# A merged stage of projection, experts and queries: where its norms and its last statistics stand

**Profile.** One profiled execution on the slowest core, in us unless ns is written; L12 is line 12 of the kernel. 1 busy time (PEld: TensorE's weight loads), 2 busy tenths in 40 slices (PEclk: granted clock), 3 DMA queues, 4 the chain that ended last, 5 costly groups with the idle time before them and its releaser, 6 DMA issues. The chain is left out here.

```text
span 1884.3 us, 38712 instructions
## 1 busy us (share of the span) xinstructions
PE 1693.5 (90%) x15103; PEld 692.7 (37%) x15103; DVE 1577.5 (84%) x2278; ACT 1378.4 (73%) x2666; POOL 318.9 (17%) x585
## 2 busy tenths in 40 slices
PE   7958989999999999998999999999989997788993
PEld 3512222332332233222322222222235555566772
DVE  3898999989989998887899999999758885667777
ACT  3706979889889988997899999999965554344443
POOL 0910011211121111101101010100014443300002
PEclk9957999999999999999999999999999999799995
DMA  4000000000000000200000000000020000000001
GB/s 131 1 1 1 2 1 1 2 1 2 2 2 2 1 2 2 91 2 1 2 2 2 2 2 1 2 1 2 1 80 1 1 1 1 1 1 1 1 1 45
DMA packets 12689, 18.63 MB, mean 10 GB/s; under 512 B 1856, under 2 KB 10560, under 8 KB 12256
## 3 DMA queue, kind: packets, MB, share of 16 engines
q1 hardware_dynamic: 11664, 14.78, 2.4%
q10 hardware_dynamic: 848, 1.38, 0.2%
HBM read 14.07 MB, written 2.10 MB: 9 GB/s over the span
## 5 line engine op out<-in xcount | busy, mean ns | idle before, releaser
L907 DVE TENSOR_REDUCE mxp<-ps_m 128x2 f32<-128x1024 f32 (+1 forms) x960 | 1088.9, 1187 | 93.5 <-PE ps_m L710 91.7
L842 ACT ACTIVATE work<-ps_s 128x512 f32<-128x512 f32 x1856 | 1010.7, 598 | 135.3 <-PE ps_s L723 87.4
L737 PE MATMUL ps_av<-work,vst 128*32 128x256 f32 x7424 | 596.8, 393 | 11.7 <-ACT avs L849 11.1
L710 PE MATMUL ps_m<-k_stack,qa 48*128 48x512 f16 (+1 forms) x2048 | 380.2, 369 | 24.1 <-DVE mxp L907 23.5
L723 PE MATMUL ps_s<-qb,k_stack 50*128 50x512 f16 x1856 | 366.0, 384 | 30.8 <-ACT work L842 24.9
L737 PEld LDWEIGHTS ps_av<-work,vst 128*32 128x32 f32 x7424 | 147.4, 108 | 347.2 <-ACT work L842 258.8
L723 PEld LDWEIGHTS ps_s<-qb,k_stack 50*128 50x128 f16 x1856 | 109.7, 93 | 424.3 <-ACT work L842 407.8
L710 PEld LDWEIGHTS ps_m<-k_stack,qa 48*128 48x128 f16 x2048 | 105.7, 95 | 66.8 <-DVE mxp L907 56.1
L568 POOL TENSOR_SCALAR mtmp<-negm 128x16 f32<-128x16 f32 x32 | 8.2, 255 | 531.4 <-DVE negm L912 531.2
L822 ACT COPY qb<-ps_s 128x1024 f16<-128x1024 f16 x32 | 32.6, 1018 | 48.2 <-PE ps_s L662 48.2
L2160 ACT CAST oph<-ops_p 128x512 f16<-128x512 f32 x64 | 30.9, 507 | 42.7 <-PE ops_p L2073 42.7
(11 more groups left out here) (394 smaller groups left out, 2082.1 us busy)
## 6 DMA issues: line engine op xcount, KB each, us to landing
x_res<-in_x SPq DMA_DIRECT2D x4, 512.0 KB, 13.7
w_experts<-in_w_experts SPq DMA_DIRECT2D x1, 2048.0 KB, 7.6
out<-x_res SPq DMA_DIRECT2D x8, 256.0 KB, 2.1
v_rows<-in_ctx_c SPq DMA_DIRECT2D x1, 1664.0 KB, 12.6
ctx_n<-in_ctx_n SPq DMA_DIRECT2D x1, 1248.0 KB, 7.5
work<-in_ctx_t SPq DMA_DIRECT2D x1, 784.0 KB, 10.9
w_qkv<-in_w_qkv ACTq DMA_DIRECT2D x1, 768.0 KB, 11.2
w_qkv<-in_w_qkv SPq DMA_DIRECT2D x1, 768.0 KB, 4.3
```

The source lines that it names most:

```text
L710: m = pe.matmul(ps_m[:, b, e, col:col + width], qa[n % 3][e * HALF:e * HALF + MAXROWS, j, a, :], STACKS[g][e * HALF:e * HALF + MAXROWS, gr ...
L737: m = pe.matmul(ps_av[32 * h:32 * h + 32, cols], vst[n % 2][:, t, h, :], pbuf[(tau[n] + t) % 2][:, h, cols], start=(t == 0 and half == 0), ...
L842: a.activation(pbuf[g % 2][:, h, :], ps_s[:, b, :], ACT.Exp, scale=factor).then_inc(s["exp"], 1)
L907: v.tensor_reduce(dst, src, AX.X, ALU.max).then_inc(s["mred"], 1)
```

**Old kernel.**

| | us |
|---|---|
| time, median of 3 (lowest to highest) | 1885.92 (1885.84 to 1888.4) |
| the profiled execution's own time | 1886.25 |
| its span | 1884.3 |
| PE (matmul) busy | 1693.5 (90%) |
| DVE busy | 1577.5 (84%) |
| ACT busy | 1378.4 (73%) |
| POOL busy | 318.9 (17%) |

**Task.**

```python
def _layernorm(x, axis=-1, eps=1e-05):
    m = jnp.mean(x, axis=axis, keepdims=True)
    v = jnp.var(x, axis=axis, keepdims=True)
    return (x - m) / jnp.sqrt(v + eps)
...
    return jnp.einsum('bld,ed->ble', out, Wo) + bo          # _L0_xattn_ref
...
    logits = jnp.einsum('bsd,ed->bse', x, gate_w)           # _L0_ffn_ref
    topk_vals, topk_idx = jax.lax.top_k(logits, TOP_K)
    topk_weights = jax.nn.softmax(topk_vals, axis=-1)
    one_hot = jax.nn.one_hot(topk_idx, N_EXPERTS, dtype=x.dtype)
    weights_full = jnp.einsum('bsk,bske->bse', topk_weights, one_hot)
    expert_out = jnp.einsum('bsd,edh->bseh', x, weight)
    out = jnp.einsum('bse,bseh->bsh', weights_full, expert_out)
...
    q = _norm_last(jax.nn.relu(q) + EPS)                    # _L1_attn_ref
    k = _norm_last(jax.nn.relu(k) + EPS)
    q = _norm_last(q ** FOCUS)
    k = _norm_last(k ** FOCUS)
    kv = jnp.einsum('bhnd,bhne->bhde', k, v)
...
    x = x + _L0_xattn_ref(_layernorm(x, axis=-1), ctx_768, ...)
    x = x + _L0_ffn_ref(_layernorm(x, axis=-1), ...)
    x = x + _L1_attn_ref(_layernorm(x, axis=-1), ...)
```

**Patch.** The groups of tiles of a norm are listed with the iteration that computes them. The expert norm has five groups (tiles 0-1, 2-5, 6-9, 10-13, 14-15, in the head and in iterations 0, 4, 8 and 10) in place of four (in the head and at 2, 6 and 10). The focused norm keeps its four groups, at 5, 9, 13 and 16 in place of 5, 9, 13 and 17. VectorE empties bank 0 ahead of the front half of a norm; the statistics stand ahead of the focused front, and the back halves behind the rectifier. In all iterations the residual of the output projection stands ahead of the second emptying of bank 0 in place of behind it. ScalarE empties bank 1 ahead of the square root. In iteration 16 the rectifier stands ahead of the last statistics.

```diff
-    LEAD, LAG, RING, LN = 6, 6, 4, 4
+    LEAD, LAG, RING = 6, 6, 4
+    EXPERT_NORMS = ((0, 2, None), (2, 6, 0), (6, 10, 4), (10, 14, 8), (14, 16, 10))
+    FOCUSED_NORMS = ((0, 4, 5), (4, 8, 9), (8, 12, 13), (12, 16, 16))
...
+        def norm_at(norms, n):
+            return next((g for g, (lo, hi, step) in enumerate(norms) if step == n), None)
...
         @block.scalar
...
-                if expert_norm(n) is not None:
-                    root(expert_norm(n), s["wvar"], s["wroot"])
-                if focused_norm(n) is not None:
-                    root(focused_norm(n), s["fvar"], s["froot"])
                 if n < T:
                     weigh(n, 1)
+                if norm_at(EXPERT_NORMS, n) is not None:
+                    root(EXPERT_NORMS, norm_at(EXPERT_NORMS, n), s["wvar"], s["wroot"])
+                if n < T and norm_at(FOCUSED_NORMS, n) is not None:
+                    root(FOCUSED_NORMS, norm_at(FOCUSED_NORMS, n), s["fvar"], s["froot"])
                 if n + 1 < T:
                     prepare(n + 1)
...
                 if f is not None:
                     value(f)
+                if n >= T and norm_at(FOCUSED_NORMS, n) is not None:
+                    root(FOCUSED_NORMS, norm_at(FOCUSED_NORMS, n), s["fvar"], s["froot"])
...
         @block.vector
...
-            for t in range(LN):
+            residual(0, 0)
+            residual(1, 1)
+            expert_norm_front(0)
+            residual(2, 2)
+            expert_norm_back(0)
+            for t in range(3, LEAD):
                 residual(t, t % 3)
-            norm_front(0, s["wstat"], s["wsum"], s["wvar"])
-            residual(4, 1)
-            norm_back(0, s["wsum"], s["wroot"], wrstd, wnmr, s["wrows"])
-            residual(5, 2)
             low(0)
             whole(mixture(0))
             for n in range(T + LAG):
...
-                if ge is not None:
-                    norm_front(ge, s["wstat"], s["wsum"], s["wvar"])
-                if gf is not None:
-                    norm_front(gf, s["stat"], s["fsum"], s["fvar"])
                 if n < T:
                     whole(accumulate(n, 0))
-                if ge is not None:
-                    norm_back(ge, s["wsum"], s["wroot"], wrstd, wnmr, s["wrows"])
-                if gf is not None:
-                    norm_back(gf, s["fsum"], s["froot"], frstd, fnmr, s["frows"])
-                if 0 <= n - 1 < T:
-                    statistics(n - 1)
-                if f is not None:
+                    if ge is not None:
+                        expert_norm_front(ge)
+                    if n >= 1:
+                        statistics(n - 1)
+                    if gf is not None:
+                        focused_norm_front(gf)
+                    if f is not None:
+                        relu(f)
+                    if ge is not None:
+                        expert_norm_back(ge)
+                    if gf is not None:
+                        focused_norm_back(gf)
+                    if n + 1 < T:
+                        low(n + 1)
+                    if f is not None:
+                        third(f)
+                    if t is not None:
+                        residual(t, 2)
+                    whole(accumulate(n, 2))
+                    if n + 1 < T:
+                        whole(mixture(n + 1))
+                else:
                     relu(f)
-                if n + 1 < T:
-                    low(n + 1)
-                if f is not None:
+                    if n == T:
+                        statistics(n - 1)
                     third(f)
-                if n < T:
-                    whole(accumulate(n, 2))
-                if t is not None:
-                    residual(t, 2)
-                if n + 1 < T:
-                    whole(mixture(n + 1))
+                    if gf is not None:
+                        focused_norm_front(gf)
+                        focused_norm_back(gf)
```

More of the change, by code:

```diff
@@ L1264, in projected, with norm_of @@
             return n + LEAD if n + LEAD < T else None
[L1266 to L1270, removed]
+        def norm_at(norms, n):
+            return next((g for g, (lo, hi, step) in enumerate(norms) if step == n), None)
+        def norm_of(norms, n):
+            return next((g for g, (lo, hi, step) in enumerate(norms) if lo == n), None)
         @block.sync
@@ L1469, in copy_pair, with root @@
                 e.copy(xo[c % 2][:, lo:hi, :], lane(c)[:, lo:hi, :]).then_inc(s["copied_wf"], 1)
-            def root(g, wait, done):
+            def root(norms, g, wait, done):
                 e.wait_ge(wait, g + 1)
-                cols = slice(g * LN, g * LN + LN)
+                cols = slice(norms[g][0], norms[g][1])
                 e.activation(tmp[:, 0, cols], tmp[:, 1, cols], ACT.Sqrt).then_inc(done, 1)
@@ L1478, in expert_rows @@
                     e.wait_ge(s["turned_e"], n - 1)
-                if n % LN == 0:
-                    e.wait_ge(s["wrows"], 2 * (n // LN) + 2)
+                if norm_of(EXPERT_NORMS, n) is not None:
+                    e.wait_ge(s["wrows"], 2 * norm_of(EXPERT_NORMS, n) + 2)
                 e.activation(xe[n % 2][:, :], x[:, n, :], ACT.Identity, bias=wnmr[:, n:n + 1], scale=wrstd[:, n:n + 1]).then_inc(s["xe"], 1)
@@ L1485, in focused_rows @@
                     e.wait_ge(s["turned_wf"], PAIRS + f - 2 + LAG + 1)
-                if f % LN == 0:
-                    e.wait_ge(s["frows"], 2 * (f // LN) + 2)
+                if norm_of(FOCUSED_NORMS, f) is not None:
+                    e.wait_ge(s["frows"], 2 * norm_of(FOCUSED_NORMS, f) + 2)
                 e.activation(xf[f % 2][:, :], x[:, f, :], ACT.Identity, bias=fnmr[:, f:f + 1], scale=frstd[:, f:f + 1]).then_inc(s["xf"], 1)
@@ L1525, in value @@
                 e.copy(v_ring[f % RING][:, :, 0:P], bank[2][:, 0:D].rearrange("p (j c) -> p j c", j=2)).then_inc(s["vout"], 1)
-            for c in range(PAIRS):
-                copy_pair(c, 0, 4)
-            root(0, s["wvar"], s["wroot"])
+            copy_pair(0, 0, 4)
+            copy_pair(1, 0, 4)
+            copy_pair(2, 0, 4)
+            root(EXPERT_NORMS, 0, s["wvar"], s["wroot"])
             expert_rows(0)
@@ L1569, in residual, with norm_front @@
                 v.bn_stats(st[:, t, :], x[:, t, :]).then_inc(s["wstat"], 1)
-            def norm_front(g, seen, chain, var):
-                cols = slice(g * LN, g * LN + LN)
-                v.wait_ge(seen, g * LN + LN)
+            def norm_front(norms, g, seen, chain, var):
+                cols = slice(norms[g][0], norms[g][1])
+                v.wait_ge(seen, norms[g][1])
                 c = Counted(v, chain, 5 * g)
@@ L1581, in norm_front, with norm_back @@
                 v.scalar_tensor_tensor(tmp[:, 1, cols], tmp[:, 0, cols], 0.25, tmp[:, 1, cols], ALU.mult, ALU.add).then_inc(var, 1)
-            def norm_back(g, chain, root, rstd, nmr, rows):
-                cols = slice(g * LN, g * LN + LN)
+            def norm_back(norms, g, chain, root, rstd, nmr, rows):
+                cols = slice(norms[g][0], norms[g][1])
                 v.tensor_tensor(nmr[:, cols], st[:, cols, 1], st[:, cols, 4], ALU.add).then_inc(chain, 1)
@@ L1671, in whole, with expert_norm_front, expert_norm_back, focused_norm_front @@
                     pass
-            for t in range(LN):
+            def expert_norm_front(g):
+                norm_front(EXPERT_NORMS, g, s["wstat"], s["wsum"], s["wvar"])
+            def expert_norm_back(g):
+                norm_back(EXPERT_NORMS, g, s["wsum"], s["wroot"], wrstd, wnmr, s["wrows"])
+            def focused_norm_front(g):
+                norm_front(FOCUSED_NORMS, g, s["stat"], s["fsum"], s["fvar"])
+            def focused_norm_back(g):
+                norm_back(FOCUSED_NORMS, g, s["fsum"], s["froot"], frstd, fnmr, s["frows"])
+            residual(0, 0)
[4 more added lines that the diff above has]
+            for t in range(3, LEAD):
                 residual(t, t % 3)
-            norm_front(0, s["wstat"], s["wsum"], s["wvar"])
-            residual(4, 1)
-            norm_back(0, s["wsum"], s["wroot"], wrstd, wnmr, s["wrows"])
-            residual(5, 2)
             low(0)
@@ L1681, in _ @@
             for n in range(T + LAG):
-                f, t, ge, gf = focused(n), projected(n), expert_norm(n), focused_norm(n)
-                if ge is not None:
-                    norm_front(ge, s["wstat"], s["wsum"], s["wvar"])
-                if gf is not None:
-                    norm_front(gf, s["stat"], s["fsum"], s["fvar"])
+                f, t, ge, gf = focused(n), projected(n), norm_at(EXPERT_NORMS, n), norm_at(FOCUSED_NORMS, n)
                 if n < T:
                     whole(accumulate(n, 0))
-                if ge is not None:
-                    norm_back(ge, s["wsum"], s["wroot"], wrstd, wnmr, s["wrows"])
-                if gf is not None:
-                    norm_back(gf, s["fsum"], s["froot"], frstd, fnmr, s["frows"])
-                if 0 <= n - 1 < T:
```

(18 more changed lines are left out.)

**Estimate beforehand.** It took VectorE and TensorE as nearly level before the queries, TensorE waiting for VectorE's residual with them. Terms +2.4 +2.6 -2.9 +0.6 -1.2 -1.1 sum to +0.4 us: 1886.3 us, no change, range 1883.4 to 1889.0.

**Effect.** The kernel needs nearly the same time, 0.21% less.

The kernel after takes 1882.89 us (median of 17 executions, 1881.28 to 1884.33), the kernel before, measured beside it, 1887.05 us (17 executions, 1885.24 to 1888.4). The ratio is 0.9979, 95% interval 0.9971 to 0.9986: 4.2 us less, faster by just over 0.2%. Forecast were 1886.3 us and no change, range 1883.4 to 1889.0.

A forecast was written before the change was run, and what follows sets the result against it.

The forecast's parts named there:

- Iterations 0 to 5, before the queries: Stage before the queries start: norms cost +2.4 us and VectorE's wait for the projection +2.6 us.
- VectorE's wait at the residual: Iterations 1, 2 and 3: VectorE waits 0.9 us in each for the projection's product, +2.6 us together.
- The term for the norms: Before the queries: norms at 0, 4, 5 instead of 2, 5, about 1.4 us each, and later table loads, +2.4 us.
- the norms' term: Norms' added cost: +2.4 us before the queries; with queries +0.6 us from back halves and late table loads.
- Iterations with queries: Four iterations with queries gain 2.9 us by the residual; norms at 8, 9 and 10 take back 0.6 us.
- The residual's mechanism: With queries, TensorE no longer waits 0.66 us (1.07 in iteration 6) for the residual before the values: -2.9 us.
- Head: Start of the stage: the norm over two tiles ends VectorE's idle 1.03 us before its first `low`, -1.2 us.
- Tail: End of the stage: last statistics, waiting 2.91 us for GpSimd, no longer hold up a ready rectifier, -1.1 us.
- The strongest way to the other side: Before iteration 6, norms and residual's wait hide in slack: about 1881.5 us; faster by over 0.2% had chance 0.10.

**Why the prediction was wrong.**

**The main cause of the outcome.** The kernel is 4.2 us faster (ratio 0.9979, 0.9971 to 0.9986), and the trace puts 3.12 us of it in the changed stage, with the largest share in the iterations that have queries: from the mixture of tile 6 to that of tile 15 it takes 88.96 us instead of 92.82 us. There the residual of the projection, which TensorE needs before the values, now stands ahead of VectorE's second emptying of bank 0. With that one thing undone the stretch takes 92.02 us. It needs the new order of a norm's work beside it: the residual's new place alone, put into the kernel before, brought 1.06 us (91.76 us) and no measurable time, since in the iterations with a norm VectorE itself was late. With the whole new order and the norms left in those same iterations the stretch took 88.83 us. Of that order it is the back half, now behind the rectifier of the queries, that counts: with the front half and the square root put back to their old places the stretch did not lengthen (88.46 us); no run moved the back half alone. The second gain is the head, 1.81 us. Against them stand +1.95 us before the queries and +0.60 us in the tail.

**Step by step.** The forecast was no change, 1886.3 us, as a sum of +0.4 us; from the last unchanged mark on, the traces have -3.79 us.

- *Iterations 0 to 5, before the queries, +5.0 us forecast (+2.4 for the norms, +2.6 for VectorE's wait at the residual), +1.95 us measured. The term for the norms failed.* The two parts come apart in the kernel after with only the residual put back behind the emptying. Without the wait the stretch takes 46.82 us, against 47.53 us before, so that the norms' term is -0.71 us and not +2.4. With the wait it takes 49.48 us, so that the wait is +2.66 us, as forecast: VectorE stands idle for some 1.07 us until the projection's product is there, and iterations 1 and 3 take 8.13 instead of 7.26 us. The forecast priced one norm more at 1.4 us and table loads that start later at 1.0 us. A norm's price was right where one left or came without the wait: iteration 2 went from 8.66 to 7.26 us, iteration 4 from 7.25 to 8.60. Iteration 5 has a norm in both kernels and became 0.26 us shorter, so that no cost of a later table load shows. The added norm stands in iteration 0, and that iteration became 0.38 us shorter (8.44 to 8.06 us; 8.14 in the kernel after) in place of 1.4 us or more longer. In the kernel before, VectorE stood idle for 2.33 us in it ahead of `low` (the low half of the next tile's turned rows); in the kernel after the norm's work stands there and 0.17 us of idle are left. The two kernels, before and after:

```profile
1410.43 0.42 DVE L1596 SCALAR_TENSOR_TENSOR pxl<-pturn_e,pxh 128x256 f16<-128x256 f32 x1 [2.33 <-ACT pxh L1497]
```

```profile
1409.73 0.42 DVE L1601 SCALAR_TENSOR_TENSOR pxl<-pturn_e,pxh 128x256 f16<-128x256 f32 x1 [0.17 <-ACT pxh L1499]
```

  The earlier head helps too: TensorE has its products ready, and ScalarE empties bank 1 0.38 us after the mixture instead of 2.26 us. No run has the shorter head without this norm, so the share of each in iteration 0 is open. Where the wait and a norm fall into one iteration, the norm fills the wait: with it an iteration takes 8.48 us, without it 8.12. That is no part of the miss, as the forecast had the wait in iterations 1 to 3 alone, which have no norm.
- *Iterations with queries, -2.3 us forecast (-2.9 for the residual, +0.6 for the norms), -3.86 us measured. The residual's mechanism held where there is no norm; the norms' term had the wrong sign.* (The waits that the forecast names add up to 3.05 us, three of 0.66 and one of 1.07, not to 2.9.) Iteration 7, without a norm, went from 10.53 to 9.96 us, as the wait of 0.66 us let one expect. In the iterations with a norm the wait was not worth its length: with the residual's new place alone TensorE's wait in iteration 6 was gone, and the iteration took 11.25 us in place of 11.14, iteration 9 11.25 in place of 10.97. The 1.21 us by which iteration 6 is shorter in the kernel after come from its norm, which moved to iteration 4: with the residual put back it still took 9.81 us. The norms' iterations got cheaper too, 10 and 13 without any residual in them (9: 10.97 to 10.36 us, 10: 10.40 to 9.84, 13: 10.45 to 10.05), because the back half no longer stands ahead of the rectifier. This shows in two kernels whose VectorE work in iterations 9 and 13 differs in the place of the back half alone: ahead of the rectifier they take 11.25 and 10.45 us, behind it 10.51 and 9.61 us. The later front half and table load do cost, as forecast, but 0.50 us over the whole stretch (88.46 us with both ahead of the emptying again).
- *Head, -1.2 us forecast, -1.81 us measured.* The step holds, mis-sized. With four expert groups and the first over four tiles again, the head took 16.88 us instead of 14.91 us.
- *Tail, -1.1 us forecast, +0.60 us measured. The step holds for the order of the work and missed the clock.* Up to the reduction of the tile in iteration 16 the tail is 1.04 us shorter (10.73 against 11.77 us), by the rectifier ahead of the last statistics. Then four matmuls take 1.91 us instead of 1.03 us: TensorE's granted clock is at half, 1.2 GHz (the line below, busy time by stretch of the kernel after; the clock is the third figure from the end). From one reduction to the next there, 5.94 us pass instead of 4.31 us, which takes 1.63 us back.

```profile
1560.00:1562.00 2.00, 2.00 (x7) 1.65 (x7) 1.62 (x3) 0.64 (x2) 0.23 (x1) 0.50 0.00 0
```

- *The rest of the program, nothing forecast, -0.67 us measured*, of which the linear attention, up to the next stage's first table load, gives some -0.9 us: its text is unchanged, but the half-clock stretch falls elsewhere. The two kernels in the busy times by stretch, before and after, at the same place of it (32.97 and 32.84 us behind its first instruction):

```profile
1616.00:1620.00 4.00, 4.00 (x16) 3.46 (x17) 1.54 (x5) 1.11 (x4) 0.97 (x2) 0.60 0.00 0
```

```profile
1614.50:1618.50 4.00, 4.00 (x28) 3.57 (x27) 2.39 (x8) 2.99 (x9) 1.23 (x3) 1.00 0.00 2
```

At a granted clock of 0.60 TensorE begins 16 matmuls in 4 us, at full clock 28.

**The strongest way to the other side**, a time of 1881.5 us if norms and wait hid in slack before the queries (the forecast's own terms give 1881.3 us), named half of what happened: the norms' term cost nothing there (-0.71 us), the wait did not hide (+2.66 us). That this wait costs what it seems to was shown by taking it away: with the residual first only where there are queries, the stretch before them took 46.84 us instead of 49.48, that with queries stayed at 88.91 us, and the whole took 1879.34 us (ratio to before 0.9963, 0.995 to 0.9977). So the change contains one order that is right in one half of the loop and wrong in the other.

**What stays open.** Profiled twice, the kernel after shows the clock at half in the middle of the tail, with the same 1.6 us both times; that it does so in every execution is not shown. It also falls there in the kernels with the norms ahead of the emptying and with four expert groups, which keep the residual first in all iterations; it does not in the four profiles in which the emptying comes first before the queries. The idle time of TensorE just ahead is 2.22 or 2.23 us in all eight, so that this idle time alone does not decide it. Why the clock falls in one and not in the other was not found. The part of the program behind the stage, unchanged, took between 304.31 and 305.89 us in the eight profiles, so that differences of the whole time below some 1.6 us are not explained by the stage alone.

**What to carry to other kernels.**

Price an engine's added work in the very iteration that gets it, and as that iteration will be after the change. An average price misses idle time that stands there already (2.33 us in iteration 0, where the added norm cost nothing), and a wait that one part of the change makes is slack for another part: a norm cost 1.35 us without the wait and 0.36 us beside it. A wait that ends is worth its length only if no other engine is as late: in an iteration with a norm a wait of 1.07 us went and the iteration did not shorten. The order of two instructions that free and feed another engine is best tried stage by stage; here the same swap cost 0.87 us in one kind of iteration and gave 0.57 us in the other. Compare stretches between marks that both kernels have, counted from the last mark that the change can't touch: here the 17 executions of one kernel lie 3 us apart, and the stretches of two profiles 0.03 us.

**What the runs showed of the hardware.**

- A table load cost ScalarE 1.283 us and nothing more that the rows show: in the kernel after it starts at 1448.99 us, right behind the copy of bank 1, and the root follows at 1450.28 us. It did not wait for what its function waited for: in the kernel before, a load ran from 1398.23 to 1399.51 us, and its root stood waiting for VectorE until 1401.03 us. The Trainium skill, "ScalarE: Activation LUTs", section "What ACT_TABLE_LOAD costs", has the same 1283 ns and adds a drain of some 1380 ns to each switch. The trace agrees with the first figure; the second does not show in these rows, and the measurement decides.
- The part of the program ahead of the stage, the same in all kernels, ended between 1388.96 and 1391.67 us in the eight profiles. These 2.7 us are as much as most of the effects told of here.
- TensorE's clock fell to half at places that two profiles of one kernel share (tails of 32.83 and 32.82 us) and that differ between kernels with the same 15103 matmuls: 1.63 us in the tail and about 0.9 us in the linear attention went with it.
